# Down products of the last expert layer with 256 columns, and a second addition on VectorE

## The edit

The two weight halves of an expert's down matrix lie side by side. For the high half of the rows one matmul now takes both, 256 columns, so that high by high plus low by high stands in the left 128 columns of Y and high by low in the right ones. ScalarE copies the left sum as before; VectorE then adds the right one, and only this releases the bank and the store.

```diff
--- before.py
+++ after.py
@@ -297,9 +297,9 @@
             "logit_mm", "counts_done", "before_mm"])
         w1_hi_done, w1_lo_done, w2_hi_done, w2_lo_done = map(
             sem, ["w1_hi_done", "w1_lo_done", "w2_hi_done", "w2_lo_done"])
-        (up3_mm, gelu_done, h3_done, ht3_mm, ht3_hi_done, ht3_lo_done, down3_mm, y3_done, x3_turned, x3_read,
+        (up3_mm, gelu_done, h3_done, ht3_mm, ht3_hi_done, ht3_lo_done, down3_mm, half3_done, y3_done, x3_turned, x3_read,
          orow_done) = map(sem, ["up3_mm", "gelu_done", "h3_done", "ht3_mm", "ht3_hi_done", "ht3_lo_done",
-                                          "down3_mm", "y3_done", "x3_turned", "x3_read", "orow_done"])
+                                          "down3_mm", "half3_done", "y3_done", "x3_turned", "x3_read", "orow_done"])
         out_done = [sem("out_done_even"), sem("out_done_odd")]
 
         steps = [0]
@@ -759,12 +759,15 @@
             def down3(n):
                 pe.wait_ge(ht3_lo_done, n + 1)
                 need(pe, y3_done, n)
-                y = Y[:, 0:P]
+                y = Y[:, 0:2 * P]
                 for c in range(2):
-                    at, hi, lo = slice(c * P, (c + 1) * P), DOWN3 + 2 * P * c, DOWN3 + 2 * P * c + P
-                    pe.matmul(y, hT3_hi[:, n % 2, at], weights3(n, hi, P), start=(c == 0), stop=False)
-                    pe.matmul(y, hT3_hi[:, n % 2, at], weights3(n, lo, P), start=False, stop=False)
-                    last = pe.matmul(y, hT3_lo[:, n % 2, at], weights3(n, hi, P), start=False, stop=(c == 1))
+                    at, hi = slice(c * P, (c + 1) * P), DOWN3 + 2 * P * c
+                    low = (y[:, 0:P], hT3_lo[:, n % 2, at], weights3(n, hi, P))
+                    if c == 1:
+                        pe.matmul(*low, start=False, stop=False)
+                    last = pe.matmul(y, hT3_hi[:, n % 2, at], weights3(n, hi, 2 * P), start=(c == 0), stop=(c == 1))
+                    if c == 0:
+                        pe.matmul(*low, start=False, stop=False)
                 last.then_inc(down3_mm, 1)
 
             pe.wait_ge(w2_lo_done, 1)
@@ -1074,7 +1077,7 @@
                 r = (NTT + n) % 4
                 act.wait_ge(down3_mm, n + 1)
                 act.wait_ge(y_out[r], 16 * ((NTT + n) // 4))
-                nc.scalar.copy(ysb3[:, r, :], Y[:, 0:P]).then_inc(y3_done, 1)
+                nc.scalar.copy(ysb3[:, r, :], Y[:, 0:P]).then_inc(half3_done, 1)
 
             high_rows3(0)
             for n in range(NTT3 + 3):
@@ -1664,6 +1667,11 @@
                 dve.tensor_tensor(hT3_lo[:, n % 2, :], HT3[n % 2][:, 0:H3], hT3_hi[:, n % 2, :].bitcast(F32),
                                   ALU.subtract).then_inc(ht3_lo_done, 1)
 
+            def add_y3(n):
+                r = (NTT + n) % 4
+                dve.wait_ge(half3_done, n + 1)
+                dve.tensor_tensor(ysb3[:, r, :], ysb3[:, r, :], Y[:, P:2 * P], ALU.add).then_inc(y3_done, 1)
+
             def combine3(q):
 
                 r = (QUADS0 + q) % 3
@@ -1715,6 +1723,8 @@
                     low_rows3(GROUP3_AT[n])
                 if 2 <= n < NTT3 + 2:
                     low_h3(n - 2)
+                if n >= 3:
+                    add_y3(n - 3)
                 if n == 4:
                     pick_steps(3)
                 if n == 8:
```

## The computation

```python
def _L3_ffn_ref(hidden_states, Wg, W1, W2):
    ...
    h = jnp.einsum('ecd,edf->ecf', exp_batches, W1)
    inp, gate = jnp.split(h, 2, axis=-1)
    h = jax.nn.gelu(inp, approximate=False) * gate
    exp_out = jnp.einsum('eci,eid->ecd', h, W2)
    gathered = exp_out[flat_e, jnp.minimum(pos_safe, cap - 1)]
    contrib = jnp.where(keep, gates_f, 0.0)[:, None] * gathered
    out = jax.ops.segment_sum(contrib, tok, num_segments=N)
    return out.reshape(Bx, Cx, d)
...
x = x + _L3_ffn_ref(_L3_cond_ref(cond_1024, x, L3_cond_W, L3_cond_b, L3_cond_alpha), L3_ffn_Wg, L3_ffn_W1, L3_ffn_W2)
```

## Baseline

| what | value |
|---|---|
| time, median of 3 runs | 984.52 us (984.08 to 986.33) |
| the profiled execution: its own time, its span | 984.29 us, 982.1 us |
| TensorE matmuls busy in the span | 653.3 us (67%) |
| VectorE busy | 602.6 us (61%) |
| ScalarE busy | 422.3 us (43%) |
| GpSimd busy | 328.4 us (33%) |

### Profiler output for the unedited kernel

How to read it: one execution, slowest core, us unless ns; L and a number is a source line. 1 busy time by engine, 2 the same in 40 slices (tenths; PEclk the granted TensorE clock), 3 DMA queues, 4 the chain that set the end, 5 groups by cost and what they waited for, 6 DMA issues and landing times.

```text
span 982.1 us, 12849 instructions
## 1 busy us (share of the span) xinstructions
PE 653.3 (67%) x3483; PEld 522.8 (53%) x3483; DVE 602.6 (61%) x1388; ACT 422.3 (43%) x889; POOL 328.4 (33%) x304
## 2 busy tenths in 40 slices
PE   2720899879988985478690000677655879999960
PEld 1720889668876864223470000455444768888850
DVE  5871577566766654345495969676874555656631
ACT  3520444343433332121586445674632446555530
POOL 2647772600071001700003630013575162341614
PEclk9999999799989887575795555686875779999985
DMA  9601332210231101200000000400020123343421
GB/s 345 268 0 53 106 109 71 85 38 25 59 83 51 30 21 49 54 3 0 0 1 0 0 0 0 128 1 14 30 70 32 44 84 91 110 113 98 122 68 57
DMA packets 67315, 61.66 MB, mean 63 GB/s; under 512 B 8242, under 2 KB 58418, under 8 KB 66612
## 3 DMA queue, kind: packets, MB, share of 16 engines
q1 hardware_dynamic: 59060, 44.08, 14.0%
q0 software_dynamic: 8192, 16.79, 6.1%
HBM read 31.67 MB, written 29.16 MB: 62 GB/s over the span
## 4 chain that ended last, share of the span: by engine, by line
PE 51%; DVE 21%; ACT 10%; issue 9%; POOL 5%; DMA 3%; SPq 0%; DVEq 0%; POOLq 0%; ACTq 0%
PE bank L511 4%; PE bank L530 4%; PE bank L447 3%; PE bank L490 3%; PE bank L491 3%; PE bank L492 3%; PE bank L499 2%; PE bank L448 2%; PE bank L449 2%; PE bank L748 2%; PE bank L765 2%; ACT gate_s L923 2%; PE bank L766 2%; PE bank L749 2%; PE bank L750 2%
## 5 line engine op out<-in xcount | busy, mean ns | idle before, releaser
L1769 POOL DMA_INDIRECT xnrow<-yrows,idx x64 | 60.8, 950 | 200.7 <-DMA yrows<-ysb 182.2
L1812 POOL DMA_INDIRECT hsrow<-yrows,idx x64 | 60.6, 946 | 106.0 <-DMA yrows<-ysb 87.4
L511 PE MATMUL bank<-wall,hT_hi 128*128 (+1 forms) x255 | 80.4, 349 | 4.2 <-DVE ysb L1269 3.0
L848 ACT ACTIVATE silu<-bank 128x352 f32<-128x352 f32 x85 | 39.6, 466 | 98.6 <-PE bank L492 98.6
L1659 DVE TENSOR_TENSOR h<-bank,gelu 128x256 f32<-128x256 f32 x92 | 38.9, 423 | 69.2 <-ACT gelu L1066 69.2
L1801 POOL DMA_INDIRECT xrows<-hsrow,idx x64 | 63.2, 988 | 43.7 <-DVE idx L1601 25.4
L1757 POOL DMA_INDIRECT xrows<-xnrow,idx x64 | 62.2, 973 | 31.4 <-issue 31.4
L1259 DVE TENSOR_TENSOR hT_lo<-bank,hT_hi 128x384 fp32r<-128x384 f32 x85 | 47.1, 554 | 35.8 <-ACT hT_hi L853 35.7
L585 PE MATMUL bank<-con,tiny 128*1 128x128 f32 x5 | 1.9, 372 | 94.9 <-DVE tiny L1376 94.9
L490 PE MATMUL bank<-wall,xg_hi 128*128 x170 | 60.8, 358 | 1.8 <-DVE xg_lo L1241 1.8
L765 PE MATMUL bank<-wall,hT_hi 128*128 x184 | 55.4, 301 | 9.2 <-DVE hT_lo L1664 7.9
(11 more groups left out here) (317 smaller groups left out, 2164.8 us busy)
## 6 DMA issues: line engine op xcount, KB each, us to landing
yrows<-ysb SPq DMA_DIRECT2D x177, 64.0 KB
xg<-xrows SPq DMA_DIRECT2D x39, 256.0 KB, 3.1
xrows<-zeros SPq DMA_DIRECT2D x4, 1024.0 KB, 11.1
wall_raw<-in_w_up SPq DMA_DIRECT2D x8, 352.0 KB, 10.6
tok<-in_x SPq DMA_DIRECT2D x1, 2048.0 KB, 8.9
wall_raw<-in_w SPq DMA_DIRECT2D x2, 1024.0 KB, 6.5
out<-orow SPq DMA_DIRECT2D x8, 256.0 KB, 2.5
xrows<-zeros SPq DMA_DIRECT2D x2, 960.0 KB, 12.7
```

Source lines behind the costliest of these rows:

```text
L511: last = pe.matmul(y, hT_hi[0:rows, n % 2, at], weights(n, rows, DOWN0 + 2 * P * c, 2 * P), start=(c == 0), stop=(c == 2))
L1769: nc.gpsimd.indirect_dma_start(out=yg[:, k, s - STEP0[c], :], out_offset=None, in_=yrows[c], in_offset=bass.IndirectOffsetOnAxis(ap=idx[:, ...
L1812: nc.gpsimd.indirect_dma_start(out=yg3[:, k, s - 8 * c, :], out_offset=None, in_=yrows3[c], in_offset=bass.IndirectOffsetOnAxis(ap=idx[:, ...
```

## Expected

TensorE was taken to set the last expert layer's pace; some 6 us gained over 23 four-tile groups, against losses at six combine steps, the end and early tiles, left about 4.5 us less: 980.0 us, range 973.5 to 986.0.

## Measured

Change in run time: +0.77%.

The changed kernel takes 990.47 us (988.79 to 990.89, 6 runs) against 984.72 us (981.73 to 986.33, 6 runs) for the kernel before: a ratio of 1.0077, 95% interval 1.0047 to 1.0106. The two medians alone divide to 1.0058, which lies in that interval. The kernel is 0.6 to 0.8% slower, where 980.0 us was forecast. The profiled execution took 990.69 us, its span is 988.1 us (982.1 before).

The account below looks back on a forecast made before the run.

Parts of the forecast that it names:

- what the wide matmuls save: Last expert layer: down products take about 0.46 us instead of 0.70; TensorE alone goes from 1.58 to about 1.36 us a tile.
- 1.44 us for a plain tile: Last expert layer, chain from the up products through gelu, product, low half and add: about 1.44 us a tile.
- Four tiles, with one turn of new rows among them: Last expert layer: four tiles go from 7.06 to about 6.8 us, some 6 us less over 23 groups.
- the tiles behind new rows: Every fourth tile, where new rows are turned and VectorE is already last: the add costs about 0.23 us more.
- the combine steps: Last expert layer: about 0.4 us lost at each of six combine steps, which now begin behind an add.
- both ends of the layer: Last expert layer: 0.3 us lost at the end; some slow-clocked early tiles may give back 1 us.
- The way to the other side: Add fully on VectorE's chain in most tiles, early slot counting delayed: 0.1 us a tile lost, 990 us; slower outcome 0.15.

## Review

### Why the prediction was wrong

**The main cause.** All tiles of the last expert layer share one PSUM bank for their down products. The change put VectorE's add behind ScalarE's copy in the release of that bank. The ring of down products, copy, add and hand-over back to TensorE is 1.59 us long, the pace that TensorE's own work had set before. So TensorE's shorter work bought nothing in plain tiles (those that turn no rows and stand behind no turn and no combine step), and where VectorE comes late to the add, tiles grew. With the sums of every other tile in a second bank, so that the down products wait only for the release of two tiles before, plain tiles fell from 1.59 to 1.38 us and the kernel took 975.58 us (ratio to the kernel before 0.9937) instead of 990.47 (1.0077).

**About right: what the wide matmuls save.** The forecast was that TensorE alone would go from 1.58 to about 1.36 us a tile. With the wide matmuls and no add, the high by low product left out of the output, it went to 1.38, and the kernel took 971.91 us. Part of the match is luck: the down products, priced at 0.46 us from pairs in the first expert layer, hold TensorE for 0.55 us until the next up products, and the first up matmul after them takes 0.23 us until the next one instead of 0.29, which was not forecast.

**Wrong: 1.44 us for a plain tile.** This is the step that failed: 1.59 us was measured, as before. The chain that was followed began at the up products (gelu, product with the gate, low half, add). The chain that ended last began at the down products themselves: 0.71 for them, 0.04, copy 0.27, 0.03, add 0.29, and 0.25 from the end of the add to the next down products. The prediction named the longer release and did not add up this ring. Four tiles, with one turn of new rows among them, were to go from 7.06 to about 6.8 us; by the medians after the change they take 1.59 + 1.59 + 1.83 + 2.15 = 7.16. The length of the old one could be read from the trace before: at the very end no up products stand between the down products of neighbouring tiles, and there (timeline of the kernel before)

```profile
946.46 0.32 PE L765 MATMUL bank<-wall,hT_hi 128*128 x1 [0.33 <-ACT ysb L1077]
...
947.08 0.28 PE L767 MATMUL bank<-wall,hT_lo 128*128 x1
...
947.39 0.27 ACT L1077 COPY ysb<-bank 128x128 f32<-128x128 f32 x1 [0.86 <-PE bank L767]
...
947.90 0.32 PE L765 MATMUL bank<-wall,hT_hi 128*128 x1 [0.31 <-ACT ysb L1077]
```

the copy releases TensorE and a tile takes 1.44 us: the old ring, 0.14 us under the pace of 1.58. The add and its start put 0.32 us on it, the wide matmuls take about 0.19 off the down products, and the sum is about 1.57. With the six narrow matmuls kept and only the add put in, a plain tile took 1.77 us, and the kernel 1000.01.

The Trainium skill says on the page "Perfetto Trace Analysis", under "Matmuls", that independent groups of matmuls should rotate through different PSUM banks, so that emptying one overlaps the next group's matmuls. The run with two banks for the sums agrees, with 1.38 us a plain tile against 1.59.

**Mis-sized: the tiles behind new rows.** Where new rows are turned and split, VectorE comes last to the next tile, and the add was to cost 0.23 us more there; it cost 0.30 (1.85 to 2.15), 3.60 us over 12 tiles, and as much in each of four tiles behind turns of three tiles of rows instead of four (1.61 to 1.91). With two banks they are back at 1.84 and about 1.61, although VectorE's work is the same.

**About right: the combine steps.** A loss of 0.4 us at each of six steps was forecast. The tiles behind them lost 2.59 us in sum, 0.43 each (median 2.55 to 3.09 us); the tiles that turn the rows of the step, shorter by the wide matmuls, returned 1.41 in sum. Of the 0.54 us in the median, 0.20 comes with no add at all (2.75), about what the tile ahead is shorter by. The add with two banks puts 0.23 on that (2.98), and the shared bank the last 0.11. That the 0.23 is VectorE's queue, in which the step stands behind an add, fits these runs and was not tested alone.

**Not foreseen: the loads.** SyncE issues the loads of new rows in order behind the stores of earlier tiles, and a store now waits for the add. In the changed kernel the tiles that turn new rows take up to 2.50 us (2.29 before) where 1.82 is possible; with the loads issued two tiles earlier they take at most 1.84, 2.6 us less in sum, yet the kernel still takes 1.0033 of the time before. So the loads were a part, and not the cause; how large a part of the time stays open.

**Mis-sized: both ends of the layer.** At the end 0.3 us was to be lost. The last three distances grew from 4.35 to 5.27 us, by 0.12 to 0.15 us each from the longer ring and 0.5 more in the last one, where the down products took 1.22 us instead of 0.71. TensorE had waited 1.45 and 0.65 us for adds shortly before, and its granted clock, 1.00 from 951 to 952 us, was 0.50 (1.2 GHz) from 953 to 954. At the start 1 us was to be given back; the first fifteen distances fell by 0.2 us, from 40.40 to 40.23.

**The way to the other side** that the prediction named, 0.1 us lost in each tile and 990 us, came true in its number, by luck. Its mechanism, the add in full on VectorE's chain in most tiles and a later start of the layer, holds only for the tiles behind new rows; in the plain ones it was the bank's ring, and they lost nothing. The first down products of the layer came at 769.85 us, no later than before (770.22).

### What to carry to other kernels

Before taking work off the engine that sets the pace, add up every ring that a buffer closes, from the first write to its release and the hand-over back to the writer: here the next one stood 0.14 us behind, at 1.44 against 1.58. A stretch where the usual filling work is missing, such as the last tiles, shows the length of such a ring directly. An operation that is moved into a release needs a second buffer with it; the same add was harmless in plain tiles once there were two banks (1.38 us with it, 1.38 with the add left out).

### What the runs showed of the hardware that was not expected

The hand-over from the release of the bank to the next matmul is 0.24 to 0.25 us: from the end of ScalarE's copy at 947.66 to 947.90 in the kernel before, and from the end of VectorE's add at 872.87 to 873.12 in the kernel after. The hand-over from the copy to the add is 0.03 us in the same tile of the kernel after (872.55 to 872.58). In a ring that both close, the step back to TensorE is thus nearly as long as the add itself.
